# Expert ranks: wider comparison blocks and rank products in column tiles

### What is the reference?

```python
x = x + attention(layernorm(x))
x = x + experts(layernorm(x))
x = x + state_space(layernorm(x))
x = x + experts(layernorm(x))

def _route(tokens, router_w):
    capacity = int(math.ceil(T / E * CAPACITY_FACTOR))   # 2048 / 8 * 1.25 = 320
    probs = jax.nn.softmax(tokens @ router_w.T, axis=-1)
    top1_idx = jnp.argmax(probs, axis=-1)
    top1_prob = jnp.max(probs, axis=-1)
    order = jnp.lexsort((-top1_prob, top1_idx))
    ...
    keep_sorted = pos_in_group < capacity
    ...
    return jnp.where(keep, top1_idx, 0)
```

### Which lines change?

- `onehot` is padded with zeros to 32 columns per tile; `before` holds eight blocks instead of six.
- Groups 0 and 1 are interleaved tile by tile; for tiles 8 to 15 one comparison of 1024 columns makes the blocks of both.
- The rank products of groups 0 to 2 are issued four blocks at a time, with the one-hot as the stationary operand (32 columns) in four column tiles of TensorE and the block as the moving one. Ranks then lie along the columns: ScalarE copies them to SBUF and TensorE transposes them back. Group 3 goes as before.
- One `slots` call for groups 0 and 1, behind block 38; one for group 2 behind block 54; group 3 last. Before, groups 0, 1 and 2 had theirs behind blocks 19, 35 and 51. The calls of `y_out` move from blocks 29 and 53 to 32 and 56.
- `fold_rows` moves to memory shared with other stages, which adds one wait to the state-space stage.

```diff
 FILL = 112
 QUAD = 32
 EARLY = 3
-OUT_STEPS = (29, 53)
+OUT_STEPS = (32, 56)
 STEPS = 4 * TILES
-RANK_RING = 6
+RANK_RING = 8
 INNER, STATE, TAPS = 256, 128, 4
 SHEADS, SW = 4, 64
 XC = INNER // P
...
         z_log = sb("z_log", [P, TILES, EXPERTS])
         e_log = sb("e_log", [P, TILES, EXPERTS])
         w_log = sb("w_log", [P, TILES, EXPERTS])
-        onehot = sb("onehot", [P, TILES, EXPERTS], BF16)
+        onehot = sb("onehot", [P, TILES, QUAD], BF16)
         r8 = sb("r8", [P, 9, TILES])
         slot = sb("slot", [P, TILES], U32)
 
...
                 for c in range(4):
                     dve.tensor_tensor(diag[:, 4 * c:4 * c + 4, :], ident[:].unsqueeze(1).to_broadcast([P, 4, P]),
                                       prob[:, 4 * c:4 * c + 4].unsqueeze(2).to_broadcast([P, 4, P]), ALU.mult).then_inc(s_dg, 1)
-                dve.tensor_tensor(onehot[:], leftb, left_of.unsqueeze(2).to_broadcast(wide), ALU.is_equal).then_inc(s_oh, 1)
+                dve.tensor_tensor(onehot[:, :, 0:EXPERTS], leftb, left_of.unsqueeze(2).to_broadcast(wide), ALU.is_equal).then_inc(s_oh, 1)
 
                 dve.tensor_scalar(elsewhere, left_of, float(EXPERTS), None, ALU.is_lt)
                 link(dve.scalar_tensor_tensor(base, left_of, -float(CAP), own_row[:], ALU.mult, ALU.subtract))
...
                 if f == 0:
                     dve.tensor_scalar(xn[:, :, D], own_row[:], -float(SLOTS), None, ALU.add)
 
-                def slots(g):
-
-                    tl = slice(4 * g, 4 * g + 4)
-                    dve.wait_ge(s_rk, STEPS * f + TILES * (g + 1))
-                    link(dve.tensor_tensor(w_log[:, tl, :], bank[g][:, 0:4 * EXPERTS].rearrange("p (t e) -> p t e", t=4),
-                                           onehot[:, tl, :], ALU.mult))
-                    link(dve.tensor_reduce(rank[:, tl], w_log[:, tl, :], AX.X, ALU.add))
+                def slots(first, last):
+
+
+                    tl, tiles = slice(4 * first, 4 * last + 4), 4 * (last + 1 - first)
+                    own = w_log[:].rearrange("p t e -> p (t e)")
+                    if last == 3:
+                        dve.wait_ge(s_rk, STEPS * (f + 1))
+                        parts = own[:, 0:4 * EXPERTS].rearrange("p (t w) -> p t w", t=4)
+                        ins = dve.tensor_tensor(parts, bank[3][:, 0:4 * EXPERTS].rearrange("p (t e) -> p t e", t=4),
+                                                onehot[:, tl, 0:EXPERTS], ALU.mult)
+                    elif last == 2:
+                        dve.wait_ge(s_rr, 3 * f + 3)
+                        parts = own.rearrange("p (t w) -> p t w", t=4)
+                        ins = dve.tensor_tensor(own.rearrange("p (t q e) -> p t q e", t=4, q=4),
+                                                bank[2].rearrange("p (t q e) -> p t q e", t=4, q=4)[:, :, :, 0:EXPERTS],
+                                                onehot[:, tl, 0:EXPERTS].unsqueeze(2).to_broadcast([P, 4, 4, EXPERTS]), ALU.mult)
+                    else:
+                        parts = own.rearrange("p (t w) -> p t w", t=8)
+                        for g in range(2):
+                            dve.wait_ge(s_rr, 3 * f + g + 1)
+                            ins = dve.tensor_tensor(own[:, g * 64:(g + 1) * 64].rearrange("p (t a e) -> p t a e", t=4, a=2),
+                                                    bank[g].rearrange("p (t a q e) -> p t a q e", t=4, a=2, q=2)[:, :, :, g, 0:EXPERTS],
+                                                    onehot[:, 4 * g:4 * g + 4, 0:EXPERTS].unsqueeze(2).to_broadcast([P, 4, 2, EXPERTS]),
+                                                    ALU.mult)
+                    link(ins)
+                    link(dve.tensor_reduce(rank[:, tl], parts, AX.X, ALU.add))
                     dve.scalar_tensor_tensor(chosen[:, tl], rank[:, tl], float(CAP), elsewhere[:, tl], ALU.is_lt, ALU.mult)
                     link(dve.tensor_tensor(place[:, tl], rank[:, tl], base[:, tl], ALU.add))
                     link(dve.tensor_tensor(place[:, tl], place[:, tl], chosen[:, tl], ALU.mult))
-                    dve.tensor_tensor(slot[:, tl], place[:, tl], own_row[:, tl], ALU.add).then_inc(s_slot, 1)
-
-
-                for n in range(STEPS):
+                    dve.tensor_tensor(slot[:, tl], place[:, tl], own_row[:, tl], ALU.add).then_inc(s_slot, last + 1 - first)
+
+                def compare(n, g, j, wide_by=1):
+
+
+                    past(dve, s_rk, STEPS * f + max(0, n + wide_by - RANK_RING))
+                    pj = prob[:, j:j + 1]
+                    columns = prow[:, g * HALF:(g + wide_by) * HALF]
+                    blocks = before[:, n % RANK_RING:n % RANK_RING + wide_by, :].rearrange("p n c -> p (n c)")
+                    if j // 4 == g:
+                        own = (3 - j % 4) * P
+                        ins = dve.scalar_tensor_tensor(blocks, columns, pj, tri_tiny[:, own:own + HALF], ALU.subtract, ALU.is_lt)
+                    else:
+                        ins = dve.tensor_scalar(blocks, columns, pj, None, ALU.is_lt if g < j // 4 else ALU.is_le)
+                    ins.then_inc(s_bf, wide_by)
+
+
+                for g in range(2):
+                    dve.wait_ge(s_pwc, 4 * f + g + 1)
+                    compare(g, g, 0)
+                for j in range(1, TILES):
+                    if j < 8:
+                        compare(2 * j, 0, j)
+                        compare(2 * j + 1, 1, j)
+                    else:
+                        compare(2 * j, 0, j, 2)
+                for n in range(2 * TILES, STEPS):
                     g, j = n // TILES, n % TILES
                     if j == 0:
                         dve.wait_ge(s_pwc, 4 * f + g + 1)
-
-                    past(dve, s_rk, STEPS * f + max(0, n - RANK_RING + 1))
-                    pj = prob[:, j:j + 1]
-                    columns = prow[:, g * HALF:(g + 1) * HALF]
-                    if j // 4 == g:
-                        own = (3 - j % 4) * P
-                        ins = dve.scalar_tensor_tensor(before[:, n % RANK_RING, :], columns, pj, tri_tiny[:, own:own + HALF], ALU.subtract, ALU.is_lt)
-                    else:
-                        ins = dve.tensor_scalar(before[:, n % RANK_RING, :], columns, pj, None, ALU.is_lt if g < j // 4 else ALU.is_le)
-                    ins.then_inc(s_bf, 1)
-                    if g > 0 and j == 3:
-                        slots(g - 1)
+                    compare(n, g, j)
                     if n in OUT_STEPS:
                         y_out(f, OUT_STEPS.index(n))
-                slots(3)
+                    if n == 2 * TILES + 6:
+                        slots(0, 1)
+                    if n == 3 * TILES + 6:
+                        slots(2, 2)
+                slots(3, 3)
                 y_out(f, 2)
                 y_out(f, 3)
                 for e in range(1, EXPERTS):
...
                     statistics(b)
                     dve.tensor_scalar(norms[:, 0, tl], meanvar[:, tl, 1], EPS, None, ALU.add)
                     dve.tensor_scalar(norms[:, 1, tl], meanvar[:, tl, 1], 1.0 + EPS, EPS * EPS, ALU.mult, ALU.add).then_inc(s_ln, 1)
+                dve.wait_ge(m_wt, 4)
                 dve.wait_ge(s_rstd, 2 * k + 1)
                 for i in range(BT):
                     ins = dve.tensor_scalar(un[:, i, :], x[:, i, :], meanvar[:, i, 0:1], norms[:, 1, i:i + 1],
...
                 act.wait_ge(s_lt, f + 1)
                 act.activation(prow[:, 0:HALF], bank[4], ACT.Copy).then_inc(s_lc, 1)
 
+                def rank_copy(g):
+
+                    act.wait_ge(s_rk, STEPS * f + TILES * max(2, g + 1))
+                    if g == 2:
+                        act.wait_ge(s_rr, 3 * f + 1)
+                    act.activation(rank_rows[:, g % 2, :], bank[g], ACT.Copy).then_inc(s_rc, 1)
+
                 act.wait_ge(s_zl, f + 1)
                 act.activation(e_log[:], z_log[:], ACT.Exp).then_inc(s_el, 1)
                 for i in range(16):
...
                         for c in range(4):
                             act.wait_ge(s_pw, 4 * f + c + 1)
                             act.activation(prow[:, c * HALF:(c + 1) * HALF], bank[c], ACT.Copy).then_inc(s_pwc, 1)
+                    if i == 8:
+                        rank_copy(0)
+                        rank_copy(1)
+                    if i == 12:
+                        rank_copy(2)
                     if g >= 2 and i % FT == 0:
                         act.wait_ge(s_y, ys(f, g - 2) + 1)
                     relu(f, 0, i, HALF, bank[(5, 7)[i % 2]], hidden[:, g % 2, i % FT, :])
...
                     pe.matmul(bank[c], ones[:], diag[:, 4 * c:4 * c + 4, :].rearrange("p t n -> p (t n)"),
                               start=True, stop=True).then_inc(s_pw, 1)
                 pe.wait_ge(s_oh, f + 1)
+
+                def rank_products(n):
+
+
+                    pe.wait_ge(s_bf, STEPS * f + n + 1)
+                    for m in range(n - 3, n + 1):
```

(43 more changed lines are left out.)

### What did one profiled run look like?

The page is one execution under the profiler, slowest core; times in us unless marked ns, Lnnn a source line. Parts: engine busy times, 40 slices in busy tenths (PEclk is TensorE's granted clock), DMA queues, the critical chain, the costliest instruction groups (busy, mean ns, idle before and its releaser), DMA issues.

```text
span 782.8 us, 13863 instructions
## 1 busy us (share of the span) xinstructions
PE 675.1 (86%) x5348; PEld 369.2 (47%) x5348; DVE 577.4 (74%) x1095; ACT 419.0 (54%) x781; POOL 199.4 (25%) x241
## 2 busy tenths in 40 slices
PE   5398999999999999999968889937889799887991
PEld 3143333333333333333324666724357697365781
DVE  3689999999999999899416953338676889794332
ACT  1135988888888888888963211215655432411210
POOL 4334300000000000000100451542134577045252
PEclk9699999999999999999997999977999999999896
DMA  4220232222233357620000113020000000012204
GB/s 124 48 34 2 40 68 51 49 52 52 52 55 56 55 78 81 72 30 10 3 1 0 39 53 88 29 75 2 0 0 2 0 2 1 1 42 60 77 33 126
DMA packets 43001, 32.13 MB, mean 41 GB/s; under 512 B 10476, under 2 KB 38168, under 8 KB 42936
## 3 DMA queue, kind: packets, MB, share of 16 engines
q1 hardware_dynamic: 38360, 25.53, 18.3%
q0 software_dynamic: 2368, 4.41, 1.6%
q10 hardware_dynamic: 2208, 1.31, 0.6%
HBM read 12.74 MB, written 9.86 MB: 29 GB/s over the span
## 4 chain that ended last, share of the span: by engine, by line
PE 52%; DVE 18%; issue 8%; POOL 7%; DMA 6%; ACT 6%; SPq 2%; ACTq 0%; POOLq 0%; DVEq 0%
PE obank L1538 15%; PE ebank L1522 8%; PE mbank L1499 7%; POOL y_dram L702 5%; DVE before L925 4%; PE tbank L1522 4%; DVE xbc L1054 3%; DVE before L923 2%; ACT probs L1263 2%; PE mbank L1683 2%; DVE negmax L822 1%; DMA ks<-halves 1%; ACT o_sb L1271 1%; PE mbank L1550 1%; PE mbank L1778 1%
## 5 line engine op out<-in xcount | busy, mean ns | idle before, releaser
L822 DVE TENSOR_REDUCE negmax<-mbank 128x2 f32<-128x1024 f32 x256 | 311.4, 1225 | 23.3 <-PE mbank L1499 21.5
L1263 ACT ACTIVATE probs<-ebank 128x512 f32<-128x512 f32 x325 | 185.6, 597 | 42.8 <-PE ebank L1522 18.7
L1538 PE MATMUL obank<-probs,values 128*32 128x256 f32 x2048 | 163.4, 391 | 7.1 <-ACT o_sb L1271 5.3
L1522 PE MATMUL ebank<-qs,ks 64*128 64x512 f32 x325 | 123.4, 497 | 1.4 <-DMA qs<-maxrows 1.2
L1499 PE MATMUL mbank<-ks,qs 62*128 62x512 f32 x512 | 107.9, 406 | 15.4 <-DMA ks<-halves 13.5
L1263 ACT ACTIVATE probs<-tbank 128x512 f32<-128x512 f32 x170 | 101.5, 597 | 12.1 <-PE ebank L1522 4.9
L1538 PEld LDWEIGHTS obank<-probs,values 128*32 128x32 f32 x2048 | 40.8, 108 | 96.3 <-issue 57.5
L1522 PE MATMUL tbank<-qs,ks 64*128 64x512 f32 x170 | 84.4, 497 | 0.0
L1522 PEld LDWEIGHTS ebank<-qs,ks 64*128 64x128 f32 x325 | 45.6, 183 | 62.4 <-ACT probs L1263 52.4
L1499 PEld LDWEIGHTS mbank<-ks,qs 62*128 62x128 f32 x512 | 50.4, 187 | 28.1 <-issue 15.9
L666 POOL TENSOR_TENSOR x<-x,att 128x128 f32<-128x128 f32 x16 | 7.3, 458 | 213.6 <-DVE att L844 213.6
(11 more groups left out here) (259 smaller groups left out, 998.0 us busy)
## 6 DMA issues: line engine op xcount, KB each, us to landing
w<-in_L_ffn_W_dram SPq DMA_DIRECT2D x16, 256.0 KB, 4.5
qs<-halves SPq DMA_DIRECT2D x62, 64.0 KB
ks<-halves SPq DMA_DIRECT2D x62, 64.0 KB
sorted_dram<-zeros SPq DMA_DIRECT2D x2, 1120.0 KB, 13.2
y_dram<-y_sb SPq DMA_DIRECT2D x8, 256.0 KB, 2.4
gathered<-y_dram SPq DMA_DIRECT2D x8, 256.0 KB, 3.9
sorted_x<-sorted_dram SPq DMA_DIRECT2D x14, 129.0 KB, 2.4
x<-in_L_attn_a_x_dram SPq DMA_DIRECT2D x2, 512.0 KB, 5.7
```

Of the source, the lines that this page charges most:

```text
L822: dve.tensor_reduce(negmax[:, p % 2, :, h, i], mbank[:, max_item(m) % 2, :].rearrange("p (u n) -> p u n", u=2), AX.X, ALU.max, negate=True ...
L1263: act.activation(probs[:, s % PROB_RING, e % 2, e % 4 // 2 * HALF:(e % 4 // 2 + 1) * HALF], bank_of(item), ACT.Exp, scale=ATT_SCALE).then_ ...
L1522: pe.matmul(bank_of(item), ks[k, slot, i * P:(i + 1) * P], qs[k, slot, h * HALF:(h + 1) * HALF], start=True, stop=True).then_inc(s_efill, 1)
L1538: ins = pe.matmul(bank[6][q:q + VCOLS, first:first + HALF // 2], values_flat[:, v:v + VCOLS], probs[:, s % PROB_RING, u, h * HALF + first: ...
```

### What were the times without the change?

| | |
|---|---|
| time, median of 3 runs | 782.07 us (781.39 to 783.65) |
| profiled execution, time | 785.01 us |
| profiled execution, span | 782.8 us |
| busy: TensorE, VectorE, ScalarE, GpSimd | 675.1, 577.4, 419.0, 199.4 us |
| 96 comparisons without triangle (L925), 32 with (L923): busy of the first | 39.4 us |
| 512 rank products (L1650): busy, and their weight loads | 24.8 us, 21.4 us |
| 32 scatters (L691): busy, mean | 39.0 us, 1218 ns |

### What happened to the run time?

Run time stayed within half a per cent, up by 0.41%.

The changed kernel takes 785.34 us (median of 20 runs, 781.24 to 788.98), the kernel before 782.67 us (20 runs, 779.85 to 784.54): a ratio of 1.0041, 95% interval 1.0027 to 1.0055. It is slower, by 2.7 us between the medians and by 3.2 us after the ratio.

What follows compares the result with a forecast made beforehand. The prediction took GpSimd's scatters to bound the rank stage: the sorted reload 1.5 us later per run, 3 us in two. It gave 784.8 us, between 780.5 and 787.3.

Steps and rivals of the forecast that it cites:

- What bounds the stage: Rank stage, GpSimd: eight tiles freed at once, sixteen scatters to follow instead of twelve, so GpSimd bounds it; slower 0.51.
- TensorE's cheaper rank products should move little: Rank products on TensorE: VectorE does not wait for them, so cheaper ones, twelve transposes and three copies move little.
- VectorE's last slots call 1.2 us earlier: VectorE, end of the rank stage: the last slots call was to come about 1.2 us earlier.
- The wide blocks: VectorE comparisons: eight pairs become one wide one each, saving at most 1.4 us, estimated at 1.0.
- the dropped call: VectorE: one slots call of about 1.0 us goes.
- the transposes: Wait for TensorE's transposes ahead of the first slots call: about 0.3 us later.
- the two new calls: VectorE: the two new slots calls grow by about 0.5 us in all.
- First scatter near 696.7, the last done near 719.6: GpSimd, second rank stage: scattering starts near 696.7 and ends near 719.6 instead of 718.1.
- the forecast pace of four beside a busy VectorE: GpSimd scatters: four take about 6 us beside a busy VectorE, 1.5 each; alone 1.26 each.
- A stage later by as much as its last scatter: Sorted reload behind the scatters: it waits for all of them, 1.5 us later per run, 3 us in two.

### Why was the prediction right, and where a step of it missed?

The prediction was a loss of about 3 us in two stages, at 784.8 us; measured were 785.34 us. Its terms as written add up to 782.07 + 3 = 785.1 us, 0.3 us above the figure that it gave. (A stage is 64 comparison blocks on VectorE, in four groups of tokens; a slots call on VectorE works out the rows of finished groups, and so frees GpSimd to scatter their tiles, four to a group.)

**What bounds the stage: right.** The prediction said that GpSimd, freed late and for eight scatters at once, would become what bounds the stage. That late release is the main cause of the loss. Before, GpSimd got its first four scatters of a stage at block 19 of the 64 comparisons and rested 3.12, 2.73 and 1.25 us between its fours, so that the last slots call on VectorE decided. After, its first eight come at block 38, the sixteen run without a rest, and the last one starts 3.9 and 0.8 us later in the two traced stages. Runs from two sides show that this is the cause. With four of the sixteen scatters left out, the changed kernel fell from a ratio of 1.0041 to 0.9977 (780.75 us), while the kernel before without the same four stayed at 0.9992. And the kernel before with nothing but GpSimd's first wait moved from the first to the second slots call took 787.65 us, a ratio of 1.0064; TensorE then waited 4.85 and 4.94 us for the sorted rows, against 1.80 and 2.74 us in the kernel before.

**TensorE's cheaper rank products should move little: right.** With four scatters left out, all the rest of the change stood at 0.9977 (0.9955 to 0.9999), and the kernel before without the same four at 0.9992 (0.9970 to 1.0014); no gain can be told apart. The weight loads and products of three groups shrank from 192 products per stage to 12 sets of four, and VectorE had not waited for them. Its one wait for rank products, 0.73 us ahead of the last slots call, is for the group that the change left as it was, and is 0.73 us after as well.

**VectorE's last slots call 1.2 us earlier: wrong.** It came 0.1 us earlier in the second stage, and 0.2 in the first. The wide blocks gave what was forecast, 6.42 - 5.38 = 1.04 us, and the dropped call about 1.0. But VectorE now waits for TensorE in three new places, 0.55 us for a free block in the ring, 0.19 and 0.66 us for ranks that come back through a copy and a transpose. That is 1.40 us in sum, where the prediction had 0.3 for the transposes. And the two new calls cost about 0.65 us more, 0.44 and 0.21, where it had 0.5. A saving on an engine is what is left when the new hand-overs have been paid.

**First scatter near 696.7, the last done near 719.6: right in kind, wrong in size.** The first started at 697.44. One reason is the step from the written slots to the scatter, which the prediction took from the fifth scatter of before, 0.27 us. The first scatter of a stage, with GpSimd at rest for 20 us and more, took 0.78 us for it in the second stage of both kernels (687.15 to 687.93, and 696.66 to 697.44). The sixteen took 20.6 us from first start to last in the second stage, less than the 21.9 that followed from the forecast pace of four beside a busy VectorE, and 23.8 us in the first, where a single scatter lasted 5.10 us. So the last scatter started 0.8 and 3.9 us later, where 1.5 was forecast for each stage.

**A stage later by as much as its last scatter: missed in one stage of two.** In the first stage TensorE's wait for the sorted rows grew from 1.80 to 5.78 us. In the second it stayed (2.74 and 2.71 us), as the last rows, scattered later, took 2.33 us from there to their landing against 3.30. Why they did is open. Taken from the first comparison to the end of the expert layer, the two stretches together were 2.6 us longer in the traces, and the kernel 2.7 us between the medians (3.2 us after the ratio). That this comes near the 3 us forecast is in part luck, as in this pair of traces one stage lost more than twice its 1.5 us and the other nothing. Of the gain on VectorE that failed to come, only the part behind block 38 would have been hidden behind the queue; the part ahead of it would have let the scatters start earlier.

### What carries over to other kernels?

When two groups are interleaved so that one operation serves both, both are finished at the later time, and whatever hangs on the first one starts late. Before merging, count what the in-order engine behind it has left to do: here, in the second stage, sixteen scatters at 1.26 us at the best, the first started at 697.4, cannot start their last one before 716.3, and its rests before the change were the room it had. An engine that is busy 25% of the whole span can still be the one that sets the end of a stage.

### What did the runs show of the hardware?

- A scatter that GpSimd issues takes 0.95 to 0.96 us when VectorE is idle, and between 0.95 and 5.10 us beside a busy VectorE. The one of 5.10 us (446.08 to 451.18) lay over a row of eleven comparisons without a gap, and ended 0.1 us behind that row. Timeline of VectorE in the changed kernel, first stage:

```profile
446.62 4.44 DVE L946 TENSOR_SCALAR before<-prow,r 128x512 bf16<-128x512 f32 x11
451.72 0.29 DVE L917 TENSOR_TENSOR w_log<-mbank,onehot 128x128 f32<-128x128 f32 x1 [0.67 <-PE mbank L1712]
```

  In the second stage the same row of eleven (699.62, 4.47 us) let two scatters, of 1.22 and 1.28 us, start and end within it. What decides between the two was not tried. The Trainium skill, page "GPSIMD Engine Reference", section "Key points", says that GpSimd shares its SBUF interfaces with VectorE and contends with its instructions in a two-port mode or with two SBUF inputs. The scatters here agree with contention; which instruction held one up they do not show.
- Four rank products of 128 x 32 by 512 columns in four column tiles lasted 390 ns each and 0.40 us together: they ran side by side.
- The first scatter of a stage started 0.78 to 0.89 us after its slots were written, with GpSimd at rest for 19.7 us or more, in both stages of all seven traces. Behind rests of 0.83 to 4.70 us the step was 0.27 or 0.28 us.
- With two slots calls put on end behind block 38 of the kernel before, the granted clock of TensorE stood at 0.50 for 5 us in both rank stages, behind stretches in which TensorE had been busy 3.10 and 3.09 of 5 us, and its dense steps took 2.05 us in place of 1.14. A fall also came without such a pause: with only the padded one-hot, the moved memory and the added wait it was 0.66 for 5 us in the second stage, behind 3.82 of 5 us busy, while the kernel before kept 1.00 behind the same 3.82.
- The first sixteen expert products behind the reload (`mbank<-sortedT,w`, 128 x 320) took 4.57 us with the granted clock at 1.00, in the first stage of the kernel with those three edits, and 6.27 us in the kernel before, where it was 0.92 and 0.91 in the two stretches of 10 us around them. That is most of the 2 us by which single traces differ there.
